# A graph-attention and mixture-of-experts layer: the expert stage in slots of 128 rows instead of 256, with the split weights kept

## The edit

A slot has 128 rows instead of 256, and there are 19 slots instead of 11. During attention the 24 weight chunks of experts 1 to 3 are loaded, split into hi and lo, one or two per head, and stored as fp16 in HBM. The expert stage keeps the split weights of two experts in one tile, `wall`: expert 0's are split as before, those of experts 1 to 3 are loaded split, each once, by expert. All engines find a slot's weights by a register (`weights_of`, 0 or WHOLE). The list sorted by expert is no longer in HBM: two one-hot tiles are multiplied on TensorE into tables that name for every row of a slot its token, gate, mean and reciprocal deviation. The rows of x1 are gathered by an indirect load, normalised in the slot, and kept as the residual too. The output of the first product goes to four banks, four groups of F in each, and VectorE's split of `hid` takes 512 columns at a time. GpSimd no longer copies x1 in the output stage. The loops over heads on ScalarE, VectorE and the DMA queue, those of the output stage and those over slots are unrolled; TensorE's loop over pairs of heads stays.

```diff
-    SLOT = 2 * P
-    TT = SLOT // P
+    SLOT = P
+    FQ = 4
     SLOTS_MOE = (N + E * (SLOT - 1)) // SLOT
     CH = 2 * KC
-    W = D + 2
+    HALF = KC * F
+    WHOLE = 4 * HALF
+    PRE = (E - 1) * CH
+    PRE_OF = [range(3 * h // 2, 3 * (h + 1) // 2) for h in range(H)]
+    PRE_AT = (5, 11)
...
+            def load_pre(g):
+
+                e, c = 1 + g // CH, g % CH
+                if c < KC:
+                    src, dst = w1[e, c * P:(c + 1) * P, :], stage[g % 2][:, :]
+                else:
+                    r = (c - KC) * (F // KC)
+                    src = w2[e, r:r + F // KC, :].rearrange("(q p) d -> p q d", p=P)
+                    dst = stage[g % 2][:, :].rearrange("p (q d) -> p q d", d=D)
+                sp.dma_start(dst, src).then_inc(pre_loaded[g % 2], 16)
+
+            def store_pre(g):
+
+                e, c = g // CH, g % CH
+                sp.wait_ge(pre_lo, g + 1)
+                for k in range(2):
+                    sp.dma_start(wsp[e, 2 * (c // KC) + k, :, (c % KC) * F:(c % KC + 1) * F], pre_hl[g % 2][:, k, :]).then_inc(pre_stored[g % 2], 16)
 
             sp.wait_ge(factors, 11)
-            load_row(0, 0)
-            load_row(1, 1)
-            with sp.Fori(1, H // 2) as k:
-                h = 2 * k
-                load_row(h, 0)
-                load_row(h + 1, 1)
+            load_row(0)
+            load_row(1)
+            load_pre(0)
+            load_pre(1)
+            for h in range(H):
+                for g in PRE_OF[h]:
+                    store_pre(g)
+                    if g + 2 < PRE:
+                        load_pre(g + 2)
+                if h + 2 < H:
+                    load_row(h + 2)
...
+            def load_expert(e, i, ready):
+
+                for k in range(2):
+                    at_w = (e % 2) * WHOLE + (2 * i + k) * HALF
+                    sp.dma_start(wall[:, at_w:at_w + HALF], wsp[e - 1, 2 * i + k, :, :]).then_inc(ready, 16)
...
+            sp.wait_ge(tables, 4)
+            for e in range(2, E):
+                sp.wait_ge(w1_ready, 32 * (e - 1))
+                sp.wait_ge(w2_ready, 32 * (e - 1))
+                used = sp.value_load(last_i[0:1, e - 2:e - 1], min_val=1, max_val=SLOTS_MOE)
+                wait_apart(sp, down_mm, used)
+                for i, ready in enumerate((w1_ready, w2_ready)):
+                    load_expert(e, i, ready)
...
+            def load_rows(t):
+                at_least(pool, row_done, t - 1)
+                pool.wait_ge(next_from, t + 1)
+                pool.indirect_dma_start(out=xg[t % 2][:, :], out_offset=None, in_=x1_dram,
+                                        in_offset=bass.IndirectOffsetOnAxis(ap=from_now[t % 2][:, 0:1], axis=0)).then_inc(xg_loaded[t % 2], 16)
+
+            def await_weights(t):
+                ready = pool.value_load(ready_of[0:1, t:t + 1], min_val=32, max_val=32 * (E - 1))
+                wait_apart(pool, w1_ready, ready)
+                pool.sem_inc(slot_w1, 1)
+                wait_apart(pool, w2_ready, ready)
+                pool.sem_inc(slot_w2, 1)
+
+            load_rows(0)
+            pool.wait_ge(tables, 4)
+            for t in range(SLOTS_MOE):
+                if t + 1 < SLOTS_MOE:
+                    load_rows(t + 1)
+                    await_weights(t + 1)
+                pool.wait_ge(row_done, t + 1)
+                pool.wait_ge(next_to, t + 1)
+                if t > 0:
+                    pool.wait_ge(out_stored[(t - 1) % 2], 16 * ((t + 1) // 2))
+                pool.indirect_dma_start(out=out, out_offset=bass.IndirectOffsetOnAxis(ap=to_now[t % 2][:, 0:1], axis=0),
+                                        in_=y_sb[t % 2][:, :], in_offset=None).then_inc(out_stored[t % 2], 16)
...
+            def split_hi(g):
+                act.wait_ge(pre_loaded[g % 2], 16 * (g // 2 + 1))
+                at_least(act, pre_stored[g % 2], 32 * (g // 2))
+                act.activation(pre_hl[g % 2][:, 0, :], stage[g % 2][:, :], ACT.Copy, scale=SCALE).then_inc(pre_hi, 1)
+
+            for h in range(H):
+                act.wait_ge(s1_loaded[h % 2], 16 * (h // 2 + 1))
                 for j in range(NT):
+                    if j in PRE_AT and PRE_AT.index(j) < len(PRE_OF[h]):
+                        split_hi(PRE_OF[h][PRE_AT.index(j)])
                     if j in ON_DVE:
                         continue
-                    if not isinstance(h, int) or h > 0:
-                        act.wait_ge(g_used, NT * (h - 1) + j + 1)
-                    act.activation(gm[j][:, :], s1row[hh][:, :], ACT.Relu, bias=bias_now[hh][:, j:j + 1], scale=STEEP).then_inc(step_ready, 1)
-
-            head(0, 0, 0)
-            head(1, 1, 0)
-            with act.Fori(1, PAIRS) as p:
-                head(2 * p, 0, p)
-                head(2 * p + 1, 1, p)
-
-            def chunk_hi(t, b, c, k):
-
-                act.wait_ge(stage_loaded[c % 2], 16 * ((CH // 2) * t + c // 2 + 1))
-                if c == 0:
-                    at_least(act, down_mm, TT * (t - 1))
-                dst = wbuf[b][0][:, c, :] if c < KC else wbuf[b][2][:, (c - KC) * KC:(c - KC + 1) * KC, :].rearrange("p q d -> p (q d)")
+                    at_least(act, g_used, NT * (h - 1) + j + 1)
+                    act.activation(gm[j][:, :], s1row[h % 2][:, :], ACT.Relu, bias=steep_bias[:, j, h:h + 1], scale=STEEP).then_inc(step_ready, 1)
...
+            def rows_hi(t):
+                act.wait_ge(xn_done, t + 1)
+                at_least(act, xgtr_done, t)
+                act.activation(xg_hl[:, 0, :], xn[:, :], ACT.Copy, scale=SCALE).then_inc(xg_hi_done, 1)
+
+            def rows_T(t):
+                act.wait_ge(xgtr_done, t + 1)
+                at_least(act, up_mm, FQ * (t - 1))
+                act.activation(xgT[t % 2][:, :, :, :].rearrange("p a c q -> p (a c q)"), bank[6 + t % 2].bitcast(fp16), ACT.Copy).then_inc(xgT_done, 1)
+
+            rows_hi(0)
+            rows_T(0)
+            chunk_hi(KC + 3)
+            act.wait_ge(tables, 4)
+            act.wait_ge(b1_loaded, 16)
+            for t in range(SLOTS_MOE):
+                e = act.value_load(expert_of[0:1, t:t + 1], min_val=0, max_val=E - 1)
+                b1_now = b1_all[:, ds(e * FC, FC)]
                 for f in range(FC):
-                    act.wait_ge(up_mm, FC * t + f + 1)
-                    at_least(act, hid_lo, FC * t + f - 3)
-                    act.activation(hid[f % 4][:, :], bank[f % 4][:, 0:SLOT], ACT.Gelu_apprx_tanh, bias=b1_now[b][:, f:f + 1], scale=UNSCALE).then_inc(gelu_done, 1)
-                    if ahead and f % 4 == 3:
-                        chunk_hi(t + 1, 1 - b, f // 4, k)
-                if ahead:
-                    tokens_hi(t + 1, 1 - b, k + b)
-                    for c in range(KC, CH - 1):
-                        chunk_hi(t + 1, 1 - b, c, k)
-                    tokens_T(t + 1, 1 - b)
-                    chunk_hi(t + 1, 1 - b, CH - 1, k)
-
-            tokens_hi(0, 0, 0)
-            tokens_T(0, 0)
-            slot_loop(act, slot)
+                    g, q = f // FQ, f % FQ
+                    if q == 0:
+                        act.wait_ge(up_mm, FQ * t + g + 1)
+                        at_least(act, hid_lo, FQ * t + g - 1)
+                    act.activation(hid[g % 2][:, q, :], bank[g][:, q * P:(q + 1) * P], ACT.Gelu_apprx_tanh, bias=b1_now[:, f:f + 1], scale=UNSCALE).then_inc(gelu_done, 1)
+                    if f == 2 * FQ - 1 and t + 1 < SLOTS_MOE:
+                        rows_hi(t + 1)
+                if t + 1 < SLOTS_MOE:
+                    rows_T(t + 1)
...
+            def split_lo(g):
+                dve.wait_ge(pre_hi, g + 1)
+                at_least(dve, pre_stored[g % 2], 32 * (g // 2))
+                dve.scalar_tensor_tensor(pre_hl[g % 2][:, 1, :], stage[g % 2][:, :], SCALE, pre_hl[g % 2][:, 0, :], ALU.mult, ALU.subtract).then_inc(pre_lo, 1)
...
+            free_step(dve.tensor_scalar(lo_i[:, :], row_i[:, :], P - 1, None, ALU.bitwise_and))
+            step(dve.tensor_scalar(hi_i[:, :], row_i[:, :], 7, None, ALU.logical_shift_right))
+            step(dve.tensor_tensor(eq_slot[:, :, :], slot_i[:, :].rearrange("p (a s) -> p a s", a=1).to_broadcast([P, NT, SLOTS_MOE]),
+                                   hi_i[:, :].rearrange("p (t a) -> p t a", a=1).to_broadcast([P, NT, SLOTS_MOE]), ALU.is_equal))
             assert steps_done[0] == ROUTE_STEPS, steps_done
-            normalise(9, NT)
-            for c in range(KC + 1, CH):
-                chunk_lo(0, 0, c)
-
-
-            def tokens_lo(t, b):
+            dve.tensor_tensor(hi_val[:, :, :, :], eq_slot[:, :, :].rearrange("p t (a s) -> p t a s", a=1).to_broadcast([P, NT, 4, SLOTS_MOE]),
+                              val4[:, :, :].rearrange("p t (v a) -> p t v a", a=1).to_broadcast([P, NT, 4, SLOTS_MOE]), ALU.mult).then_inc(hot, 1)
+            dve.tensor_tensor(lo_hot[:, :, :], iota_row[:, :].rearrange("p (a q) -> p a q", a=1).to_broadcast([P, NT, P]),
```

(174 more changed lines are left out.)

300 lines of the change are left out of this document (106 added, 194 removed).

## The program it belongs to

```python
def gnn(x, adj, W_seq, a1, a2, W_out, b_out):      # N 2048, D 512, H 16 heads of 32
    seq = (x @ W_seq).reshape(N, H, DH)
    scores = leaky_relu(s1[:, :, None] + s2[:, None, :], 0.2)   # s1, s2: seq with a1, a2
    attn = softmax(scores + (1.0 - adj)[None] * -65500.0, axis=-1)
    return elu(einsum('hij,jhd->ihd', attn, seq).reshape(N, D) @ W_out + b_out)

def ffn(x, router_w, w1, b1, w2, b2):              # E 4 experts, F 2048
    ctx = cumsum(x, axis=1) / arange(1, S + 1)[None, :, None]
    probs = softmax(ctx @ router_w)
    idx, gate = argmax(probs), max(probs)
    for e in range(E):
        y += onehot[..., e:e+1] * (gelu(x @ w1[e] + b1[e]) @ w2[e] + b2[e])
    return gate * y

x = x + gnn(layernorm(x), adj, ...)
x = x + ffn(layernorm(x), ...)
```

## The kernel as it stood

| | us |
|---|---|
| median of three launches (lowest to highest) | 1231.52 (1230.81 to 1234.45) |
| the profiled execution: its own time, its span | 1233.63, 1232.0 |
| TensorE busy, of the span | 1094.9 (89%) |
| VectorE busy | 914.1 (74%) |
| ScalarE busy | 792.9 (64%) |
| GpSimd busy | 136.5 (11%) |
| from 784 to 827, one expert slot: TensorE, VectorE, ScalarE busy | 43.00, 33.50, 24.56 |
| from 190 to 650: TensorE, VectorE, ScalarE busy | 421.12, 349.27, 361.74 |
| from 690 to 750: TensorE busy; granted clock | 13.94; 0.55 |
| from 1222 to 1232: TensorE busy | 0.00 |
| splitting a weight chunk, hi on ScalarE, lo on VectorE, one of each (mean) | 1.905, 2.291 |
| VectorE waiting for TensorE before `a_sb` between 190 and 650, in all | 87.9 |

### Its profile

One profiled execution on the slowest core, in us unless ns is written; L12 is line 12 of the kernel. 1 busy time (PEld: TensorE's weight loads), 2 busy tenths in 40 slices (PEclk: granted clock), 3 DMA queues, 4 the chain that ended last, 5 costly groups with the idle time before them and its releaser, 6 DMA issues.

```text
span 1232.0 us, 40301 instructions
## 1 busy us (share of the span) xinstructions
PE 1094.9 (89%) x17122; PEld 888.8 (72%) x17122; DVE 914.1 (74%) x1551; ACT 792.9 (64%) x700; POOL 136.5 (11%) x126
## 2 busy tenths in 40 slices
PE   2996899898989898989679707999999999999996
PEld 1664899898989898989636606667667766766772
DVE  6996688878687868686478844778778777877860
ACT  4783899989787888888077604565555555555530
POOL 4000000000000000000035261102200210221010
PEclk9998999999999998999889757999999999999998
DMA  7663411011111110120154355767766766676720
GB/s 208 249 241 105 180 71 38 38 38 38 38 38 38 38 38 38 38 80 4 70 168 149 129 180 172 237 224 257 258 226 216 264 237 220 243 264 224 237 86 18
DMA packets 54400, 173.51 MB, mean 141 GB/s; under 512 B 6624, under 2 KB 6624, under 8 KB 44512
## 3 DMA queue, kind: packets, MB, share of 16 engines
q1 hardware_dynamic: 46304, 143.93, 33.9%
q0 software_dynamic: 7952, 27.36, 6.5%
HBM read 151.09 MB, written 20.09 MB: 139 GB/s over the span
## 4 chain that ended last, share of the span: by engine, by line
PE 72%; DVE 10%; ACT 4%; issue 4%; DMA 4%; POOL 2%; DVEq 0%; SPq 0%; ACTq 0%; POOLq 0%
PE psum L1263 17%; PE psum L1274 15%; PE psum L1162 13%; PE psum L1176 10%; PE psum L1163 9%; PE psum L1226 3%; ACT gm L645 3%; DMA stage<-in_L_ffn_w_dram 2%; POOL sorted_x L545 2%; DVE w_lo L916 1%; ACT w_hi L659 1%; PE psum L1232 1%; DMA s1row<-s_dram 1%; PE psum L1137 1%; DVE c_sb L860 1%
## 5 line engine op out<-in xcount | busy, mean ns | idle before, releaser
L645 ACT ACTIVATE gm<-s1row,bias_now 128x2048 uint8<-128x2048 f32 x208 | 395.5, 1988 | 70.9 <-PE psum L1163 59.5
L1162 PE MATMUL psum<-bda,gm 128*128 128x99 bf16 x4096 | 313.8, 209 | 2.6 <-DVE gm L886 1.5
L1163 PE MATMUL psum<-bdn,gm 128*128 128x66 f16 x4096 | 313.5, 194 | 2.1 <-issue 2.1
L1162 PEld LDWEIGHTS psum<-bda,gm 128*128 128x128 fp8e4 x4096 | 311.5, 97 | 3.0 <-DVE gm L886 1.8
L1163 PEld LDWEIGHTS psum<-bdn,gm 128*128 128x128 fp8e4 x4096 | 311.4, 98 | 2.2 <-issue 2.2
L916 DVE SCALAR_TENSOR_TENSOR w_lo<-stage,w_hi 128x2048 f16<-128x2048 f32 x88 | 201.5, 2291 | 89.0 <-ACT w_hi L659 88.8
L659 ACT ACTIVATE w_hi<-stage 128x2048 f16<-128x2048 f32 x88 | 167.7, 1905 | 117.0 <-DMA stage<-in_L_ffn_w_dram 117.0
L1263 PE MATMUL psum<-xgT,w_hi 128*128 128x256 f16 x1408 | 233.0, 274 | 2.0 <-DVE xgT L1068 1.2
L1274 PE MATMUL psum<-w_hi,hidT 128*128 128x512 f16 x704 | 212.8, 379 | 0.0
L886 DVE TENSOR_TENSOR gm<-gm,adj 128x512 int32<-128x512 int32 x256 | 173.9, 686 | 29.8 <-ACT gm L645 28.1
L1263 PE MATMUL psum<-xgT,w_lo 128*128 128x256 f16 x704 | 192.8, 274 | 0.0
(11 more groups left out here) (186 smaller groups left out, 1199.6 us busy)
## 6 DMA issues: line engine op xcount, KB each, us to landing
stage<-in_L_ffn_w_dram SPq DMA_DIRECT2D x88, 1024.0 KB, 5.1
adj_in<-in_adj_dram SPq DMA_DIRECT2D x16, 1024.0 KB, 4.9
s1row<-s_dram SPq DMA_DIRECT2D x16, 1024.0 KB, 4.8
sorted_x<-zeros POOLq DMA_DIRECT2D x1, 5654.0 KB, 25.4
xg<-sorted_x POOLq DMA_DIRECT2D x11, 514.0 KB, 5.4
x_in<-in_x_dram SPq DMA_DIRECT2D x16, 256.0 KB, 2.7
px<-in_x_dram SPq DMA_DIRECT2D x16, 256.0 KB, 2.8
x_dram<-x SPq DMA_DIRECT2D x16, 256.0 KB, 2.0
```

The source lines that it names most:

```text
L645: act.activation(gm[j][:, :], s1row[hh][:, :], ACT.Relu, bias=bias_now[hh][:, j:j + 1], scale=STEEP).then_inc(step_ready, 1)
L1162: pe.matmul(sums[:, it, 0:WB], gm[j][:, it * P:(it + 1) * P].bitcast(fp8), src_a[:, j, :], start=False, stop=(j == NT - 1), skip_group_che ...
L1163: ins = pe.matmul(sums[:, it, WB:WB + WD], gm[j][:, it * P:(it + 1) * P].bitcast(fp8), src_n[:, j, :], start=False, stop=(j == NT - 1), sk ...
```

## Expected

TensorE, without gaps in the expert stage, was taken to set the end. The terms gave 1231.5 - 63 - 18 - 6 + 6 = 1150 us, with some unhidden waits 1156 us, range 1135 to 1250 us.

## Timing with the edit

The edit cost 1.9% of the run time.

The kernel after the change takes 1256.22 us (median of four launches, 1254.63 to 1258.85) against 1232.99 us for the kernel before beside it: a ratio of 1.0186 with a 95% interval of 1.015 to 1.0222. It is slower by 1.9%.

A forecast was written before the change was run, and what follows sets the result against it.

The forecast's parts named there:

- The expert slot: Expert stage on TensorE: a new slot takes 21.5 us, nineteen take 409 us instead of 472, 63 us less.
- The way to the other side: First expert product: register-addressed weight loads need sequencer work, 56 ns become about 100, 160 us more, near 1300 us; slower 0.27.
- Routing: Between routing and first expert matmul, 38 us before: one-hot products, tables, gather and split need about 20 us; 18 us off.
- The output stage: Output stage: without GpSimd's copies of x1, VectorE's x1 falls from 1.15-1.22 to 0.69 us; 6 us off.
- Attention: Attention: 24 splits, 46 us on ScalarE and 55 us on VectorE, nearly all absorbed in waits; 6 us added for collisions.
- The forecast sum: Whole kernel: 1231.5 - 63 - 18 - 6 + 6 = 1150 us, before some unhidden waits for rows and weights.

## Afterwards

### Why the prediction was wrong

The forecast was 1156 us, faster; the kernel takes 1256.22 us, 1.9% slower than before.

- **The expert slot (forecast 21.5 us, 63 us saved in 19 slots): wrong, and this is the main cause of the outcome.** The forecast was 19 slots with 192 matmuls of 128 columns, 48 of 512 and 8 transposes each. The step that failed took the pace of the first product from transposes of 128 columns, 56 ns apart, whose addresses are constants. In the new kernel two sets of weights share one tile, the set is picked by a register, and a register instruction that computes the address stands before every change of weight tile, two per three matmuls. Each holds the queue for 131 ns on average before the next can follow, so three matmuls take 263 ns instead of 168 once the few instructions issued ahead are used up. The first product takes 15.5 us instead of 10.7, a slot 26.4 us instead of 21.5, the stage 502.7 us where the old one took 470.8. With the addresses as constants (right for these inputs only) and nothing else changed, the kernel took 1172.18 us: the instructions cost 84 us net. With one per three matmuls instead of two it took 1177.48 us, with three per three 1404.68 us.
- **The way to the other side: the mechanism was named, at 0.27 and 1300 us.** It said that each weight load might need sequencer work, so that the matmuls come 100 ns apart, over all 192. No row or run shows 100 ns for this: measured are 88 ns after the first 60 or so and 81 on average, and not every load pays, but every computed address. The chance was too low for a doubt that the diff itself raises: it shows the register in the weights' address, while no row of before shows TensorE doing 128-column matmuls from such an address. The range ended at 1250 us, under its own rival.
- **A number that looks like an explanation and isn't.** The Trainium skill, "TensorE: Matmul & The Clock Gate", section "Back-to-back issue gap", gives about 81 ns per matmul as the sustained pace of a stream of weight loads and matmuls with N = 128, and N/2.4 + 2.5 ns, here 55.8, as the gap of an isolated one. The 15.5 to 15.7 us for 192 matmuls, 81 ns each, seem to confirm the first. The kernel with constant addresses does not: it holds 55.8 ns over 192 matmuls with 192 weight loads, slot after slot. The measurement decides; here the second figure is right and the first only coincides.
- **Routing (18 us off, since gathers and small tables replace the scatter of all tokens): right in kind, 13.5 us in size.** The one-hot products took 7.1 us. The first gather took 9.5 us to land, beside weight loads, where the median of all 19 is 3.5 us.
- **The output stage (6 us off): wrong in two steps.** The forecast was that VectorE's x1 would fall from 1.15 to 1.22 us to 0.69 us without GpSimd's copies beside it. It got longer, 1.41 us in the steady part. In both kernels it ends 0.55 us after GpSimd's multiplication `hn`, and the last four tiles, which have no `hn` beside them, take 0.69 us with or without the copies in the kernel: the copies were not what slowed it. Nor would a shorter x1 have counted: TensorE set the pace of the stage, 4.32 us per tile before and after, and up to the first routing step the stage gained 0.9 us.
- **Attention (6 us more for collisions of the 24 weight splits with the masks): right in kind and near in size.** It took 7.7 us longer. With the splits reduced to one column it took 483.6 us again, 483.8 before the change. In the profiles of three other kernels with the same attention code it took 10 to 13 us longer, so that 7.7 is the low end. ScalarE and VectorE still waited for TensorE (36.6 us, where it was 59.5, and 60.1 us, where it was 87.9), so the total slack did not run out; on what the splits collide is open.
- **What was not seen: the gathers.** With the faster slots of the constant-address kernel, a row gather beside the load of an expert takes 11.2 us. The first time it stops TensorE for 2.8 us, and the two slots with such a gather take 2.9 and 4.6 us more than the others. The forecast sum had come to 1150 us with all matmuls at their forecast pace, and the constant-address kernel takes 1172.18 us. By its profile the difference is 9 us in the expert stage (418.2 us where 409 were forecast, the gathers 7.5 of them), about 4 in routing, 6 in the output stage and 4 in attention, less 3 us that the tail gained. These parts were read from one profile and not tried one by one.

### What to carry to other kernels

An operand whose address hangs on a register is not free: in this kernel each change to another such address is an instruction on TensorE's own queue. Count them in the program, multiply by their price, and compare with the time of the matmuls that they feed. Here one of 131 ns was hidden behind three matmuls of 128 columns (168 ns), and two were not. Behind three of 512 columns (648 ns) two were hidden; behind three of 256 columns, 327 ns at the old kernel's 109 ns each, two would be, by an estimate from these numbers. Making tiles smaller saves padded work but shortens each matmul, and so takes away what the issue was hiding behind; to keep one instruction per three matmuls (shown here only with a constant that fits these inputs), or to branch once per slot into code with constant addresses, is the thing to weigh (the branch was not tried).

### What the runs showed of the hardware that was not expected

- A register instruction that computes an operand's address takes 131 ns of TensorE's queue on average, though the trace shows it for 46 ns: 263 ns for two of them and 393 ns for three, per three matmuls of 128 columns. The weight load behind it starts 95 ns after the start of the register instruction, the next register instruction mostly 124 ns after it. Why it takes so long is open.
- The matmuls and the weight loads between the register instructions seem to add nothing to that: at two and at three instructions the matmuls' own part comes out near zero.
- A weight load with its address in a register is itself not slower: 55.8 ns per matmul with two of three addresses from a register and one register instruction per three matmuls.
- The queue works ahead: 12 register instructions of a slot started before its first matmul, and some 45 matmuls kept 56 ns before the spacing grew.
- An indirect load of 128 rows lands in 3.5 us as a median of 19, but in 9.5 to 11.5 us when megabytes of weights are on their way.
- VectorE's x1, 512 elements per partition, takes 0.69 us alone and 1.41 us when it starts 0.43 us after GpSimd's 1.30 us `hn`; in 12 of 16 tiles of both kernels it ends 0.55 us after `hn`.
